# Macaron block with a routed feed-forward on one core: the first gate with the gate matrix as the stationary operand

## The edit

From chunk 2 on, one matmul a chunk has the gate matrix as the stationary operand, and the chunk's 512 tokens stream past it. The result, 8 experts by 512 tokens, goes to bank 4 or 5. ScalarE copies it to `by_expert`, at partitions 32 times the chunk's place in its group. When a group's chunks are copied, four matmuls with a `by_expert` block as the stationary operand and columns of the identity as the moving one turn the logits back to tokens by experts (`turn_logits`). `by_expert` is cleared by GpSimd at the start. The order on TensorE changes: chunk 1's gate comes ahead of chunk 2's transposes, the rankings stand at other chunks, the means of the attention weights are taken at chunk 5 and go to bank 7, and some banks are given out otherwise.

```diff
--- before.py
+++ after.py
@@ -256,6 +256,7 @@
         exp_first = sb("exp_first", [P, 1])
 
         xc_T = sb("xc_T", [P, 2, R, P])
+        by_expert = sb("by_expert", [P, 2, R * P])
         raw = sb("raw", [P, TG_MAX, E])
 
         raw_x1 = sb("raw_x1", [P, CHUNKS * R, E])
@@ -327,6 +328,8 @@
         rest_ready, logits_ready = sem("rest_ready"), sem("logits_ready")
         g_done = sem("g_done")
         xc_done, xc_copied = sem("xc_done"), sem("xc_copied")
+        by_expert_cleared, by_expert_done, by_expert_copied = (
+            sem("by_expert_cleared"), sem("by_expert_done"), sem("by_expert_copied"))
         logits_done, logits_taken = sem("logits_done"), sem("logits_taken")
         onehot_ready, ranks_done = sem("onehot_ready"), sem("ranks_done")
         routed, tabled = sem("routed"), sem("tabled")
@@ -353,13 +356,13 @@
 
         def logits_bank(k):
             if k[0] == 0:
-                return (bank[2], bank[3], bank[2], bank[4][:, 256:512], bank[3])[k[1]]
+                return (bank[2], bank[3], bank[2], bank[2], bank[3])[k[1]]
             return bank[3][:, 256:512]
 
         def ranks_of(k):
             n = (groups[k][1] * R + 1) * E
             if k[0] == 0:
-                return (bank[6], bank[7], bank[6], bank[7][:, 256:512], bank[3][:, 256:512])[k[1]][:, 0:n]
+                return (bank[6], bank[6], bank[6], bank[6], bank[3][:, 256:512])[k[1]][:, 0:n]
             if k[1] == LAST[1]:
                 return bank[3][:, 0:n]
             return bank[4][:, 256:256 + n]
@@ -460,6 +463,7 @@
             nc.gpsimd.memset(filler[:, 0:C_TOKEN], 0.0).then_inc(fillers_made, 1)
             nc.gpsimd.iota(filler_no, [[0, 1]], base=NOBODY, channel_multiplier=0).then_inc(fillers_made, 1)
 
+            nc.gpsimd.memset(by_expert[:], 0.0).then_inc(by_expert_cleared, 1)
             nc.gpsimd.memset(gate_by_class[:], 0.0).then_inc(blocks_cleared, 1)
             nc.gpsimd.memset(v_pairs[:], 0.0).then_inc(blocks_cleared, 1)
             pool.wait_ge(blocks_cleared, 2)
@@ -667,11 +671,26 @@
                         part = probs[:, (j + 1) % 2, 2 * s:2 * s + 2, :]
                         nc.scalar.activation(part, part, ACT.Exp, scale=SCALE).then_inc(exp_done, 1)
 
+            def copy_by_expert(c):
+
+                first = groups[0, 0][1]
+                k = next(k for k in phases if k[0] == 0 and groups[k][0] <= c < sum(groups[k]))
+                act.wait_ge(by_expert_done, c + 1 - first)
+                if k[1] >= 3:
+                    act.wait_ge(logits_done, sum(groups[0, k[1] - 2]))
+                part = slice(32 * (c - groups[k][0]), 32 * (c - groups[k][0]) + E)
+                nc.scalar.activation(by_expert[part, k[1] % 2, :], bank[4 + c % 2][0:E, :],
+                                     ACT.Copy).then_inc(by_expert_copied, 1)
+
+            act.wait_ge(by_expert_cleared, 1)
             for c in range(CHUNKS):
                 copy_chunk("ffn0", c)
+                if c - 1 >= groups[0, 0][1]:
+                    copy_by_expert(c - 1)
                 for at, chunks in (groups[0, g] for g in range(LAST[0] + 1)):
                     if c == min(at + chunks - (at == 0), CHUNKS - 1):
                         deviation(("ffn0", at))
+            copy_by_expert(CHUNKS - 1)
             act.wait_ge(pack_loaded, 16 * (E + 2))
             experts(0)
             act.wait_ge(blocks_cleared, 2 + 2 * V_SLOTS)
@@ -707,7 +726,7 @@
                 dve.wait_ge(qkv_means_done, 1)
                 dve.wait_ge(gate_centred, 1)
                 nc.vector.tensor_tensor(wqkv_c[:, :, 0:QKV], wqkv_sb[:],
-                                        bank[5][:, 0:R * QKV].rearrange("p (r n) -> p r n", r=R),
+                                        bank[7][:, 0:R * QKV].rearrange("p (r n) -> p r n", r=R),
                                         ALU.subtract).then_inc(centred, 1)
                 nc.vector.tensor_copy(wqkv_c[:, :, QKV:QKVG],
                                       gate_c[:].unsqueeze(1).to_broadcast([P, R, E])).then_inc(centred, 1)
@@ -1169,6 +1188,31 @@
                                             start=True, stop=True)
                 last.then_inc(logits_done, 1)
 
+            def gate_by_expert(c):
+
+                pe.wait_ge(xc_copied, stream_no["ffn0", c] + 1)
+                done = c - groups[0, 0][1]
+                if done >= 2:
+                    pe.wait_ge(by_expert_copied, done - 1)
+                nc.tensor.matmul(bank[4 + c % 2][0:E, :], gate_c[:],
+                                 xc_T[:, stream_no["ffn0", c] % 2, :, :].rearrange("p r t -> p (r t)"),
+                                 start=True, stop=True).then_inc(by_expert_done, 1)
+
+            def turn_logits(k):
+
+                at, n = groups[k]
+                pe.wait_ge(by_expert_copied, at + n - groups[0, 0][1])
+                if k[1] >= 2:
+                    pe.wait_ge(logits_taken, phase_no[0, k[1] - (1 if k[1] == 3 else 2)] + 1)
+                    if k[1] == 4:
+                        pe.wait_ge(logits_taken, phase_no[0, 1] + 1)
+                mine = ident.rearrange("k (j e) -> k j e", e=32)[:, 0:n, 0:E]
+                logits_rows = logits_bank(k)[:, 0:n * R * E].rearrange("p (c r e) -> p r c e", r=R, e=E)
+                for r in range(R):
+                    last = nc.tensor.matmul(logits_rows[:, r], by_expert[:, k[1] % 2, r * P:(r + 1) * P], mine,
+                                            start=True, stop=True)
+                last.then_inc(logits_done, n)
+
             def gate_attended(c):
                 k = next(k for k in phases if k[0] == 1 and groups[k][0] <= c < sum(groups[k]))
                 at = (c - groups[k][0]) * R * E
@@ -1337,24 +1381,31 @@
             pe.wait_ge(gate_loaded, 16)
             pe.wait_ge(average_made, 1)
             nc.tensor.matmul(bank[4][:, 0:E], average[:], gate_sb[:], start=True, stop=True).then_inc(gate_mean_done, 1)
-            for c in range(1, CHUNKS + 1):
-                if c < CHUNKS:
-                    transpose_chunk("ffn0", c)
-                if c == 1:
-                    pe.wait_ge(gate_centred, 1)
-                gate(c - 1)
+            transpose_chunk("ffn0", 1)
+            pe.wait_ge(gate_centred, 1)
+            gate(0)
+            gate(1)
+            for c in range(2, CHUNKS):
+                transpose_chunk("ffn0", c)
+                for g in range(1, LAST[0]):
+                    if c == sum(groups[0, g]) + 1:
+                        turn_logits((0, g))
+                if c >= 3:
+                    gate_by_expert(c - 1)
                 if c == 3:
                     rank((0, 0))
-                if c == 6:
+                if c == 5:
+                    pe.wait_ge(weights_loaded, 32)
+                    nc.tensor.matmul(bank[7][:, 0:R * QKV], average[:], wqkv_sb[:].rearrange("p r n -> p (r n)"),
+                                     start=True, stop=True).then_inc(qkv_means_done, 1)
+                if c == 8:
                     rank((0, 1))
-                if c == 10:
+                if c == 12:
                     rank((0, 2))
-                if c == 14:
-                    rank((0, 3))
-                if c == 12:
-                    pe.wait_ge(weights_loaded, 32)
-                    nc.tensor.matmul(bank[5][:, 0:R * QKV], average[:], wqkv_sb[:].rearrange("p r n -> p (r n)"),
-                                     start=True, stop=True).then_inc(qkv_means_done, 1)
+            gate_by_expert(CHUNKS - 1)
+            rank((0, LAST[0] - 1))
+            turn_logits((0, LAST[0]))
+            pe.wait_ge(centred, 2)
             pe.wait_ge(w2_loaded, 16 * E)
             pe.wait_ge(routed, phase_no[0, LAST[0] - 1] + 1)
             experts(0, {RANK_TILE[0]: lambda: rank((0, LAST[0]))})
```

## What the kernel has to compute

```python
def ffn(x, gate_w, gate_b, w1, b1, w2, b2):      # x is the layernormed input
    xf = x.reshape(-1, 128)
    logits = xf @ gate_w.T + gate_b
    top1 = argmax(logits, axis=-1)
    for e in range(8):
        h = relu(xf @ w1[e].T + b1[e])           # 512 hidden
        y = h @ w2[e].T + b2[e]
        out = out + where((top1 == e)[:, None], y, 0)
    return out

x = x + 0.5 * ffn(layernorm(x), ...)
x = x + attention(layernorm(x), Wq, bq, Wkv, bkv)
x = x + 0.5 * ffn(layernorm(x), ...)
```

## The kernel as it stood

| | us |
|---|---|
| three runs | 456.76, 454.57, 456.74 (median 456.74) |
| profiled execution, own time | 454.67 |
| its span | 452.8 |
| PE busy | 410.4 (91%) |
| DVE busy | 315.0 (70%) |
| ACT busy | 334.3 (74%) |
| POOL busy | 309.5 (68%) |

### Profiler output for the unedited kernel

The page is one execution under the profiler, slowest core; times in us unless marked ns, Lnnn a source line. Parts: engine busy times, 40 slices in busy tenths (PEclk is TensorE's granted clock), DMA queues, the critical chain, the costliest instruction groups (busy, mean ns, idle before and its releaser), DMA issues.

```text
span 452.8 us, 13379 instructions
## 1 busy us (share of the span) xinstructions
PE 410.4 (91%) x3915; PEld 389.6 (86%) x3915; DVE 315.0 (70%) x1234; ACT 334.3 (74%) x976; POOL 309.5 (68%) x359
## 2 busy tenths in 40 slices
PE   4999899999999999979988888839799999999993
PEld 4999899999999999957776666729799999999993
DVE  3679497997666666648989999876678655555551
ACT  2222498888888888689998878427688888888871
POOL 2357777777777777685050887888777776777764
PEclk9999999999999999989999999568999999999998
DMA  8991524154444214830000101031533315421110
GB/s 221 340 347 61 131 73 117 63 145 127 103 107 111 65 54 128 240 99 9 2 4 1 45 27 58 20 97 36 151 102 103 106 57 148 122 73 40 42 46 12
DMA packets 54245, 43.39 MB, mean 96 GB/s; under 512 B 9853, under 2 KB 48002, under 8 KB 54176
## 3 DMA queue, kind: packets, MB, share of 16 engines
q1 hardware_dynamic: 44816, 24.41, 20.7%
q0 software_dynamic: 8640, 17.52, 11.4%
q10 hardware_dynamic: 720, 0.61, 0.5%
HBM read 23.82 MB, written 19.62 MB: 96 GB/s over the span
## 4 chain that ended last, share of the span: by engine, by line
PE 67%; DVE 8%; POOL 8%; DMA 7%; issue 4%; ACT 2%; SPq 1%; POOLq 0%; DVEq 0%; ACTq 0%
PE classes L1223 27%; PE bank L1212 18%; PE classes L1212 9%; DMA sorted_rows<-x_sb,rows 5%; POOL sorted_rows L557 4%; PE bank L1202 3%; PE bank L1260 2%; PE bank L1158 2%; DMA tile_rows<-sorted_rows 1%; DVE probs L1034 1%; PE bank L1330 1%; DVE row_max L1032 1%; POOL x_sb L513 1%; DMA x_sb<-in_x 1%; PE classes L1286 1%
## 5 line engine op out<-in xcount | busy, mean ns | idle before, releaser
L557 POOL DMA_INDIRECT sorted_rows<-x_sb,rows x128 | 125.3, 979 | 59.4 <-issue 20.9
L1223 PE MATMUL classes<-w_sb,hT 128*128 x1136 | 149.5, 275 | 0.4 <-DVE y_rows L965 0.4
L1223 PEld LDWEIGHTS classes<-w_sb,hT 128*128 128x128 f32 x1136 | 137.7, 192 | 0.6 <-issue 0.6
L596 ACT ACTIVATE hT<-bank,stage_w 128x128 f32<-128x128 f32 x380 | 108.5, 370 | 32.5 <-PE bank L1212 31.7
L1212 PE MATMUL bank<-xT,stage_w 128*128 128x128 f32 x760 | 102.5, 279 | 1.3 <-ACT stage_w L614 0.8
L1212 PEld LDWEIGHTS bank<-xT,stage_w 128*128 128x128 f32 x760 | 94.3, 195 | 1.9 <-issue 0.9
L614 ACT ACTIVATE stage_w<-w_pack 128x516 f32 x142 | 91.6, 649 | 5.5 <-DVEq L917 5.1
L565 POOL DMA_INDIRECT out_x<-y_rows,tile_rows x71 | 70.8, 997 | 25.9 <-issue 12.4
L565 POOL DMA_INDIRECT x<-y_rows,tile_rows x71 | 70.6, 995 | 24.7 <-DMA x<-y_rows,tile_rows 9.2
L951 DVE COPY xT<-bank 128x128 f32<-128x128 f32 x142 | 40.8, 289 | 64.6 <-PE bank L1202 62.4
L596 ACT ACTIVATE hT<-classes,stage_w 128x128 f32<-128x128 f32 x188 | 53.7, 370 | 16.5 <-PE classes L1212 16.2
(11 more groups left out here) (132 smaller groups left out, 518.9 us busy)
## 6 DMA issues: line engine op xcount, KB each, us to landing
tile_rows<-sorted_rows SPq DMA_DIRECT2D x142, 68.0 KB
x_sb<-x SPq DMA_DIRECT2D x16, 268.0 KB, 5.3
x_sb<-in_x SPq DMA_DIRECT2D x16, 256.0 KB, 7.3
w_pack<-in_w SPq DMA_DIRECT2D x8, 256.0 KB
sorted_rows<-x_sb,rows POOLq DMA_INDIRECT x128
w_sb<-in_w SPq DMA_DIRECT2D x8, 256.0 KB, 6.1
sorted_rows<-filler SPq DMA_DIRECT2D x17, 68.0 KB
x<-y_rows,tile_rows POOLq DMA_INDIRECT x71
```

The source lines that it names most:

```text
L557: pool.indirect_dma_start(out=sorted_rows, out_offset=bass.IndirectOffsetOnAxis(ap=rows[k][:, t:t + 1], axis=0), in_=x_sb[:, groups[k][0] ...
L596: last = nc.scalar.activation(hT[:, n % HIDDEN, c, :], bank[n % HIDDEN][:, c * P:(c + 1) * P], ACT.Relu, bias=stage_w[:, n % WEIGHT_SLOTS, ...
L1223: last = nc.tensor.matmul(bank[4 + n % 2][:, 0:D], hT[:, n % HIDDEN, c, :], w2_sb[:, bass.ds(expert[i], 1), c, :], start=(c == 0), stop=(c ...
```

## Expected

The prediction took the first row store (17.4 us) and GpSimd's store queue to set the end, with TensorE's gain off the path. It summed 456.7 + 0.3 = 457.0 us, range 454.0 to 462.0.

## Timing with the edit

New time over old: 1.0033, so close to no change.

The changed kernel takes 456.98 us (median of 20 runs, 455.28 to 459.70), the kernel before 455.61 us beside it (20 runs, 454.08 to 457.19). The ratio is 1.0033, with a 95% interval of 1.0018 to 1.0047. The profiled execution took 456.59 us, its span is 454.7 us.

A forecast was written before the change was run, and what follows sets the result against it.

The forecast's parts named there:

- the time would stay within 0.5%: Whole kernel: time within 0.5% of the kernel before, chance 0.61; faster by over 0.5% 0.15, slower 0.24.
- the freed TensorE time is off the path: Gate stage: TensorE ends well before 50 us, but expert tiles wait for GpSimd's row stores and loads, so no gain.
- the double pace: Gate stage on TensorE: pace doubles near 17 us, then 0.45 + 0.9 us a chunk instead of about 2.45.
- The strongest way to slower: Gate stage: pace never doubles, second ranking at about 32 us, gate ends near 60, experts some 8 us later, 465 us.
- the first store: GpSimd's first row store (17.4 us): chunk 1's gate 0.9 us earlier, first long gate before the ranking; moves about +0.3 us.

## Afterwards

### Why the prediction was right in its result and short in its sum

**The main cause.** The change speeds up a stage that does not set the end, and the stage behind it begins slightly later and slower. The expert tiles start when the first sorted tiles are loaded, which hangs on GpSimd's queue of row stores: their first transpose comes at 52.60 us instead of 51.87 (0.73 us later). And TensorE, which is now done with the gate stage at 48.1 us instead of 50.6, stands idle for 4.49 us in front of them, its granted clock falls to 0.50 (1.2 GHz), and the stretch from that first transpose to the first output group of the expert tiles takes 6.25 us instead of 5.57 (0.68 us more). Together that is 1.41 us; at the end of the first feed-forward it is 1.51 us, and the medians differ by 1.37 us (456.98 against 455.61, ratio 1.0033, interval 1.0018 to 1.0047).

**Partly luck: the number.** The forecast was 457.0 us and 456.98 were measured. But it was 456.7 us for the kernel before plus 0.3 us for the change. In 20 runs the kernel before took 455.61 us, 1.1 us less, and the change cost 1.37 us, 1.1 us more; the two errors cancel. What holds up is the call that the time would stay within 0.5%, and its reason, that the time saved on TensorE is not on the path.

**Right: the freed TensorE time is off the path.** It was said that TensorE would reach the double pace near 17 us, need 0.45 us for a chunk's transposes and 0.9 us for its long gate, and end well before 50 us, and that this would bring nothing. The pace did double near 17 us; a chunk costs 0.58 + 0.96 us instead of 2.45. TensorE is busy 43.99 us of the first 60 instead of 52.03, and the kernel got no shorter. "Well before 50" was too much: TensorE waited 3.80 us for ScalarE's copy of a chunk, which stands behind a square root that waited for VectorE until 39.5 us, and ended at 48.1 us. So the gate stage now waits for VectorE's statistics and picking there.

**The strongest way to slower did not happen.** It was a kernel of 465 us, and needed the pace to stay at 1.9 us a long gate, so that the second ranking came at 32 us. The first one took 1.81 us, those from about 17 to 36 us 0.96 us. The second ranking came at 25.8 us and its rows were ready at 27.5 us, while the queue took the ninth store, the first of that group, at 31.27 us, held by the landing of earlier stores.

**Too small: the first store.** The first row store was the one cost in the sum. It was put at +0.3 us, and it moved by +0.81 us (17.39 to 18.20). About 0.4 us of that is a later input load (the transposes of chunk 1 start at 7.81 instead of 7.41 us). They start later in all six profiles of the changed kernel and its variants (7.51 to 8.02 us); with one trace of the kernel before it stays open whether the change causes it. The other 0.4 us is the order on TensorE, the long gate ahead of the first ranking, close to the 0.3 us of the sum: from chunk 1's transposes to the ranking it now takes 7.87 us instead of 7.37. With the ranking put ahead of the long gate, the first store came at 16.76 us and the first expert transpose at 51.55 us: 1.44 us at the store, 0.30 of them by an earlier input load, gave 1.05 us at the start. That kernel took 456.92 us, ratio 1.0019 (0.9994 to 1.0044), too wide to price the 1.05 us.

**The missing term: what idle time does to the tiles behind it.** The prediction saw that TensorE would be done early and put nothing for it in the sum. It has a cost. With five unused 512-column matmuls in the idle time the granted clock stayed at 1.00, the stretch shrank to 4.02 us, and the kernel took 454.27 us, against 458.07 us for the changed kernel on the same chip (ratios to before 0.9966, interval 0.9949 to 0.9984, and 1.0058, interval 1.0036 to 1.0079). With four of them, which in the profiled execution left 1.52 us idle, the clock still fell there and the stretch was 5.58 us, though the median of its runs was as low (454.52 us, ratio 0.9969 on another chip). The kernel before paid part of the same price: its stretch was 5.57 us. With its short 8-column passes TensorE had hardly a gap, but it ran at the slow pace all the same (0.22 us a transpose until 55 us). So, measured against 4.02 us at full pace, 2.2 of the 6.25 us in the changed kernel are the price of the slow clock, and 1.5 us of them stood there before.

The Trainium skill, page "TensorE: Matmul & The Clock Gate", Part 1, says under "What's actually happening" that "the default state is throttled, and activity releases the throttle", and under "HAM oscillation — how this bites in real kernels" that waits for data let TensorE fall back to half rate. The traces of the changed kernel agree: the full pace came near 17 us, after the long gates had begun, and the granted clock read 0.50 behind the 4.49 us wait and 1.00 where five unused matmuls had left 0.77 us of it. The kernel before does not fit so simply: TensorE was at work from 8 to 50 us with one gap of 0.29 us and stayed at the slow pace.

**What stays open.** The part behind the first feed-forward takes 264.5 to 267.4 us from profile to profile (span less end), with no order by kernel, so single profiles cannot price less than about 3 us there. How much of the 1.37 us is the later start and how much the slower clock is read from two traces of the changed kernel, which agree within 0.5 us up to the first output, and one of the kernel before. No run undoes one of the two alone at the precision needed: with the unused matmuls the kernel also gets rid of the price that it had before the change, and with the ranking moved the interval in time holds no gain too.

### What to carry to other kernels

Before a stage is made faster, look what starts the stage behind it; if that is a DMA queue, the gain turns into idle time. Idle time of TensorE right in front of a dense stage has a price of its own: here 4.5 us of it, with half the clock behind it, made the first tiles 0.68 us slower than before, about as much as the later start (0.73 us). Filling it with five unused matmuls brought 3.1 to 3.8 us, which is more than the change had cost. When an order is changed, put the short piece that feeds a long queue ahead of the long piece of the same engine.

### What the runs showed of the hardware beyond what was expected

- TensorE can be busy without a gap and keep the slow pace. In the kernel before, PE is busy from 8 to 50 us with one gap of 0.29 us, with transposes and 8-column passes, and stays at 0.22 us a transpose; with two 512-column passes a chunk in place of the eight short ones the same transposes take 0.15 us from about 17 us on.
- Up to its first change the granted clock in these records does not tell the pace: it reads 1.00 from 52 to 56 us in the kernel before, where eight passes of an expert tile take 1.84 us, and 0.50 in the changed kernel, where the same eight take 1.84 us too. The pace of a known group is the surer measure.
- The fall can come after the idle time is over: in the profile of the kernel with four unused matmuls TensorE had stood idle for 1.52 us, ran the first two transposes at full pace (0.41 us), and became slow only in the hidden-layer groups behind them (1.44 us for eight passes, then 1.71).
